# Eight staging tiles, a remade instruction order and paired attention steps in an attention and feed-forward kernel

### Which function is being tuned?

```python
q = k = v = heads(layernorm(x))
w = einsum('bhqd,bhkd->bhqk', q, k) / sqrt(64); w = causal(w)
x = x + layernorm(softmax(w) @ v)
h = gelu(layernorm(x) @ binarize(w1).T + b1)      # w1: 4096 x 1024
x = x + layernorm(h @ binarize(w2).T + b2)        # w2: 1024 x 4096
```

### What was edited?

There are eight staging tiles for turned w1 in place of two: the four `w1c` tiles and four parts of the second `xn2f` tile, each with a semaphore of its own. The plan's durations are changed: 0.08 us less for each VectorE event, ScalarE's exponential 0.1 + 0.82 us in place of 0.17 + 0.853, its sign events 1.95 and 0.92 us in place of 2.25 and 1.05, loads of weights 2.6 us apart in place of 2.2, and a sign event may be laid down with ScalarE up to 2.2 us ahead in place of 1.2. The last entry of `STAGE` is 60 in place of 0, which spreads the pieces of the seventh window past the last attention step. Where the plan has the exponentials of both earlier steps done, it lays down the scores of two steps and then the values of two. An exponential whose tile of probabilities is still to be read by a later event of values waits for that event, and otherwise for its scores as before.

```diff
@@ -45,8 +45,8 @@
 
 NB = 4
 NX = 4
-STAGE = (20, 20, 22, 22, 24, 24, 26, 0)
-LOAD_AT, LOAD, AHEAD = 12.0, 2.2, 0.6
+STAGE = (20, 20, 22, 22, 24, 24, 26, 60)
+LOAD_AT, LOAD, AHEAD, GATE = 12.0, 2.6, 0.6, 2.2
 
 
 def plan():
@@ -95,7 +95,7 @@
 
     def vector(at, cost):
         nonlocal dve
-        dve = max(dve, at) + cost
+        dve = max(dve, at) + cost - 0.08
         return dve
 
     def power(at):
@@ -156,6 +156,8 @@
                 continue
             if kind == "st" and w >= 2 and piece < 128 * (w - 2) + 64:
                 continue
+            if kind == "st" and w == 1 and turned < 32:
+                continue
             order.append(("t1", n) if kind == "ln1" else ("t2", w, n % 4))
             pe = max(pe, ready[t]) + 0.55
             uses[b] += 1
@@ -194,10 +196,10 @@
                 return True
         i = signed
         if i < 64:
-            if (turned >= i - (1 if i < 32 else 3) and LOAD_AT + LOAD * (i + 1) <= pe and act <= pe + 1.2
+            if (turned >= i - (1 if i < 32 else 3) and LOAD_AT + LOAD * (i + 1) <= pe and act <= pe + GATE
                     and (i % 2 or dve <= pe + 1.2)):
                 order.append(("w1a", i) if i < 32 else ("w2a", (i - 32) // 4, i % 4))
-                act = max(act, pe) + (2.25 if i % 2 else 1.05)
+                act = max(act, pe) + (1.95 if i % 2 else 0.92)
                 sign_done[i] = act + 0.1
                 if i % 2 == 0:
                     sign_done[i] = max(sign_done[i], vector(pe, 1.21) + 0.1)
@@ -303,7 +305,7 @@
 
     av_at, norm_done = 0, 0.0
 
-    def value(s):
+    def value(s, more=False):
         nonlocal pe, norm_done
         w, p, kc, c0 = steps[s]
         while s in masks:
@@ -312,23 +314,23 @@
         pe = max(pe, exp_done[s] + 0.1, mask_done.get(s, 0.0))
         if kc == 0:
             pe = max(pe, norm_done)
-        pe += 0.03 * 2 * (4 - c0 // P) + 0.1
+        pe += 0.03 * 2 * (4 - c0 // P) + (0.0 if more else 0.1)
         if kc == 4 * w + 3:
             order.append(("norm", w, p))
             norm_done = vector(pe + 0.2, 0.95) + 0.1
             if p == NP - 1:
                 normed[w] = norm_done
 
-    def step(s):
+    def step(s, more=False):
         nonlocal pe, act, table
         w, p, kc, c0 = steps[s]
         if s >= 2:
             pe = max(pe, exp_done[s - 2] + 0.1)
         order.append(("sc", s))
-        pe += 0.216 * (512 - c0) / 512 + 0.1
+        pe += 0.216 * (512 - c0) / 512 + (0.0 if more else 0.1)
         act = max(act, pe + 0.25) + (1.3 if table != "exp" else 0.0)
         table = "exp"
-        act += 0.17 + 0.853 * (512 - c0) / 512
+        act += 0.1 + 0.82 * (512 - c0) / 512
         exp_done[s] = act
         if kc >= 4 * w:
             masks.append(s)
@@ -350,9 +352,17 @@
         if can:
             step(s)
             sc_at += 1
+            two = (s >= 2 and s + 1 < NS and exp_done[s - 1] <= pe + 0.2 and kept(s - 1)
+                   and t1_done[steps[s + 1][0]] is not None and t1_done[steps[s + 1][0]] + 0.1 <= pe)
+            if two:
+                step(s + 1, True)
+                sc_at += 1
             if s >= 2:
                 value(s - 2)
                 av_at = s - 1
+            if two:
+                value(s - 1, True)
+                av_at = s
             continue
         if s == NS and av_at < NS and exp_done[av_at] <= pe + 0.1:
             value(av_at)
@@ -419,7 +429,7 @@
     g = at("g", [P, 32, 512], BF16, 0)
     hst = at("hst", [P, 8, 512], F32, 32768)
     o2 = [at(f"o2_{t}", [P, D], F32, 32768 + 4096 * t) for t in range(4)]
-    stg1 = [at(f"stg1_{i}", [P, 8, P], BF16, 2048 * i) for i in range(2)]
+    stg1 = w1c + [xn2f[1][:, 2 * i:2 * i + 2, :].rearrange("p a (b q) -> p (a b) q", q=P) for i in range(4)]
     sw1 = [at(f"sw1_{i}", [P, D], BF16, 4096 + 2048 * i) for i in range(2)]
     sw2_all = at("sw2", [P, 4 * D], BF16, 16384)
     sw2 = [sw2_all[:, D * i:D * (i + 1)] for i in range(4)]
@@ -442,6 +452,7 @@
             stored[i % 2] += 16
             VSTORE[n] = tuple(stored)
     NS = len(steps)
+    PLACE = {ev: i for i, ev in enumerate(order)}
 
 
     USE, uses, held = {}, [0, 0], None
@@ -521,7 +532,7 @@
     s_w1d = [sem(f"s_w1d{i}") for i in range(4)]
     s_w1s = sem("s_w1s")
     s_w1r = sem("s_w1r")
-    s_w1st = [sem(f"s_w1st{i}") for i in range(2)]
+    s_w1st = [sem(f"s_w1st{i}") for i in range(8)]
     s_w2d = [sem(f"s_w2d{i}") for i in range(4)]
     s_w2s = sem("s_w2s")
     s_w2r = sem("s_w2r")
@@ -658,14 +669,14 @@
                 if name == "sc":
                     s = ev[1]
                     c0 = steps[s][3]
-                    act.activation(PT[s % 3][:, :, c0:512], ps_s[s % 2][:, :, c0:512], AF.Exp,
-                                   bias=-SHIFT, scale=0.125
-                                   )._wait_ge(s_sc, s + 1).then_inc(s_exp, 1)
+                    exp = act.activation(PT[s % 3][:, :, c0:512], ps_s[s % 2][:, :, c0:512], AF.Exp,
+                                         bias=-SHIFT, scale=0.125).then_inc(s_exp, 1)
+                    if s >= 3 and PLACE[("av", s - 3)] > PLACE[ev]:
+                        exp._wait_ge(s_av, s - 2)
+                    else:
+                        exp._wait_ge(s_sc, s + 1)
                 elif name == "gelu":
                     w, b = ev[1:]
-                    if w == 0 and b == 0:
-                        for i in range(2):
-                            act.wait_ge(s_w1st[i], 16 * 16)
                     if w == 0 and b == 1:
                         drained(act, *[("w2t", 7, i) for i in range(4)])
                         act.wait_ge(s_w2r, 16)
@@ -800,6 +811,9 @@
                 elif name == "t2":
                     w, t = ev[1:]
                     b, u = USE[ev]
+                    if w == 1 and t == 0:
+                        for i in range(4, 8):
+                            dve.wait_ge(s_w1st[i], 16 * 4)
                     dve.tensor_copy(xn2f[w % 2][:, :, P * t:P * (t + 1)],
                                     ps_fb[b].rearrange("p (a q) -> p a q", q=P)
                                     )._wait_ge(s_full[b], u + 1).then_inc(s_free[b], 1)
@@ -845,9 +859,9 @@
                 elif name == "w1b":
                     hc = ev[1]
                     b, u = USE[ev]
-                    if hc >= 2:
-                        dve.wait_ge(s_w1st[hc % 2], 16 * (hc // 2))
-                    dve.tensor_copy(stg1[hc % 2].rearrange("p c q -> p (c q)"), ps_fb[b]
+                    if hc >= 8:
+                        dve.wait_ge(s_w1st[hc % 8], 16 * (hc // 8))
+                    dve.tensor_copy(stg1[hc % 8].rearrange("p c q -> p (c q)"), ps_fb[b]
                                     )._wait_ge(s_full[b], u + 1).then_inc(s_free[b], 1)
                 elif name == "w1a" and ev[1] % 2 == 0:
                     hc = ev[1]
@@ -948,7 +962,7 @@
                     hc = ev[1]
                     b, u = USE[ev]
                     pool.wait_ge(s_free[b], u + 1)
-                    pool.dma_start(out=scr_w1[hc], in_=stg1[hc % 2]).then_inc(s_w1st[hc % 2], 16)
+                    pool.dma_start(out=scr_w1[hc], in_=stg1[hc % 8]).then_inc(s_w1st[hc % 8], 16)
             for t in range(4):
                 pool.wait_ge(s_acc[t], 16 * NW)
             for t in range(4):
@@ -1040,8 +1054,8 @@
                     else:
                         load_w2raw(hc - 28)
                 elif name == "w1b" and ev[1] == 31:
-                    for i in range(2):
-                        sp.wait_ge(s_w1st[i], 16 * 16)
+                    for i in range(8):
+                        sp.wait_ge(s_w1st[i], 16 * 4)
                     for n in range(4):
                         load_w1c(n)
                 elif name == "w2a":
```

### What did one profiled run look like?

The page is one execution under the profiler, slowest core; times in us unless marked ns, Lnnn a source line. Parts: engine busy times, 40 slices in busy tenths (PEclk is TensorE's granted clock), DMA queues, the critical chain, the costliest instruction groups (busy, mean ns, idle before and its releaser), DMA issues.

```text
span 2077.0 us, 39016 instructions; the slowest of 8 cores (2036.0 to 2077.0 us)
## 1 busy us (share of the span) xinstructions
PE 1759.7 (85%) x15872; PEld 837.9 (40%) x15872; DVE 824.4 (40%) x1585; ACT 1344.3 (65%) x1402; POOL 229.6 (11%) x334
## 2 busy tenths in 40 slices
PE   1243587998998989978999999999999999998597
PEld 1232343443444434434444444444444444444243
DVE  2445873364355322623245331453221622212532
ACT  2346665436654776567866888768898789887020
POOL 1121100120011000300012000120000300000100
PEclk9965599999999999999999999999999999999799
DMA  9898767277536562655426554365532633321322
GB/s 192 193 222 263 264 161 147 57 154 128 142 85 151 128 129 60 143 116 137 113 63 180 126 125 97 85 159 135 130 83 68 168 117 112 79 72 45 109 84 41
DMA packets 145728, 262.82 MB, mean 127 GB/s; under 512 B 16656, under 2 KB 82192, under 8 KB 145552
## 3 DMA queue, kind: packets, MB, share of 16 engines
q1 hardware_dynamic: 120672, 171.05, 31.8%
q0 software_dynamic: 24880, 89.27, 20.0%
HBM read 202.46 MB, written 57.80 MB: 125 GB/s over the span
## 4 chain that ended last, share of the span: by engine, by line
PE 63%; DMA 14%; DVE 8%; issue 8%; ACT 7%; POOL 1%; SPq 0%; DVEq 0%; POOLq 0%; ACTq 0%
PE ps_f L626 18%; PE ps_av L575 16%; PE ps_s L554 14%; PE ps_f L614 13%; DMA w1c<-scr_w 6%; DMA scr_w<-stg 5%; ACT PT L661 3%; ACT g L674 3%; DVE stat L712 2%; DMA scr_v<-xn 1%; ACT L661 1%; ACT L674 1%; DVE y_win L743 1%; DVE xr L785 1%; PE ps_f L600 1%
## 5 line engine op out<-in xcount | busy, mean ns | idle before, releaser
L661 ACT ACTIVATE PT<-ps_s 128x1024 bf16<-128x1024 f32 (+3 forms) x1152 | 1052.4, 951 | 512.5 <-PE ps_s L554 510.5
L575 PE MATMUL ps_av<-vt,PT 128*128 128x65 bf16 x8448 | 469.0, 197 | 111.3 <-DVE PT L737 57.9
L614 PE MATMUL ps_f<-xn2f,w1c 128*128 128x512 bf16 x2048 | 510.7, 390 | 36.8 <-DMA w1c<-scr_w 33.1
L626 PE MATMUL ps_f<-w2r,g 128*128 128x512 bf16 x2048 | 502.0, 379 | 0.2 <-DVE o L829 0.2
L575 PEld LDWEIGHTS ps_av<-vt,PT 128*128 128x128 bf16 x8448 | 329.0, 99 | 364.0 <-issue 245.3
L820 DVE TENSOR_SCALAR hst<-ps_f,stat 128x512 f32<-128x512 f32 x256 | 206.9, 809 | 521.9 <-PE ps_f L614 453.3
L554 PE MATMUL ps_s<-kq,kt 64*128 64x512 bf16 x1792 | 355.5, 393 | 24.4 <-ACT PT L661 22.9
L614 PEld LDWEIGHTS ps_f<-xn2f,w1c 128*128 128x128 bf16 x2048 | 184.0, 100 | 225.0 <-issue 56.5
L626 PEld LDWEIGHTS ps_f<-w2r,g 128*128 128x128 bf16 x2048 | 176.8, 98 | 156.5 <-issue 0.5
L554 PEld LDWEIGHTS ps_s<-kq,kt 64*128 64x128 bf16 x1792 | 86.2, 93 | 269.0 <-issue 151.8
L829 DVE TENSOR_TENSOR o<-ps_f,b2b 128x512 f32<-128x512 f32 x64 | 44.2, 690 | 324.6 <-PE ps_f L626 324.6
(11 more groups left out here) (52 smaller groups left out, 901.9 us busy)
## 6 DMA issues: line engine op xcount, KB each, us to landing
w1c<-scr_w SPq DMA_DIRECT2D x256, 256.0 KB, 2.9
vt<-scr_v SPq DMA_DIRECT2D x288, 130.0 KB, 2.6
xr<-x_in POOLq DMA_DIRECT2D x60, 512.0 KB, 9.2
kt<-scr_k SPq DMA_DIRECT2D x224, 128.0 KB, 2.8
w1raw<-w_in SPq DMA_DIRECT2D x32, 512.0 KB, 10.0
w2raw<-w_in SPq DMA_DIRECT2D x32, 512.0 KB, 5.9
out<-xr POOLq DMA_DIRECT2D x32, 512.0 KB, 3.6
out<-o POOLq DMA_DIRECT2D x32, 512.0 KB, 6.0
```

The source lines that it names most:

```text
L575: mm = pe.matmul(ps_av[:, h, 66 * qb:66 * qb + 65], PT[s % 3][:, h, P * qb:P * (qb + 1)], vt[n % NB][:, kc % 4, 65 * h:65 * h + 65], start ...
L614: mm = pe.matmul(ps_f[b], w1c[chunk % 4][:, c, :], xn2f[w % 2][:, c, :], start=(c == 0), stop=(c == 7))
L626: mm = pe.matmul(ps_f[b], g[:, k, P * t:P * (t + 1)], w2r[:, k, 512 * dh:512 * (dh + 1)], start=(k == 0), stop=(k == 31))
L661: act.activation(PT[s % 3][:, :, c0:512], ps_s[s % 2][:, :, c0:512], AF.Exp, bias=-SHIFT, scale=0.125)._wait_ge(s_sc, s + 1).then_inc(s_ex ...
```

### How fast was the old version?

| | before |
|---|---|
| time, median of 2 | 2068.06 us (2067.49 to 2068.62) |
| profiled execution | 2078.5 us, span of its slowest core 2077.0 us |
| spans of the cores | 2036.0 to 2077.0 us |
| TensorE busy | 1759.7 us (85%) |
| ScalarE busy | 1344.3 us (65%) |
| VectorE busy | 824.4 us (40%) |
| moved by DMA | 262.82 MB |

### What was expected?

Weight preparation was taken to bound the preamble, TensorE the kernel after it. Terms of 25 us (preamble), 17 us (end) and 25 us (pairs) sum to 67 us, giving 2001 us, put at 2005 for slips; range 1972 to 2042 us.

### What happened to the run time?

The kernel now needs 3.8% less time.

The changed kernel takes 1996.79 us (median of 11), the kernel before on the same chip 2075.55 us (median of 10). The ratio of their times is 0.9623, 95% interval 0.9594 to 0.9651: faster by 3.8%, some 78 us. In some executions of nearly every kernel here one die, or both, shows a lower granted clock and takes longer; the times given are medians of all executions, the ratios compare the others alone.

The account below looks back on a forecast made before the run.

Parts of the forecast that it names:

- 25 us in the preamble: Preamble: eight staging tiles take the wait for stores out of VectorE's queue; 188 us to last w1 store become about 155; 25 us.
- 17 us at the end: Last window's layer norms: 27 kept pieces, 23 us, fill idle TensorE; attention, with ScalarE busy, can't shrink by all: 17 us.
- 25 us from pairs of steps: Attention steps: about 0.1 us lost per change of work, 250 of 1152 steps lead a pair; ScalarE holds some: 25 us.
- The strongest case against a gain: Whole kernel: preamble stays DMA-bound (0 to 5 us), TensorE's waits become ScalarE's; 2048 us; chance within 2% 0.21.
- the 15 us from the end: End of the kernel, within the strongest case against a gain: the tail alone gives 15 us.

### Why the prediction came near, and where it was wrong

The forecast was 2005 us from 2068, a ratio of 0.970; measured was 0.9623. Its sum was 25 us in the preamble, 17 us at the end and 25 us from pairs of steps. By parts of the kernel (means of the cores) 12, 1 and 56 us came. The total came near because misses cancelled, which is luck.

- **Main cause.** The gain of 78 us comes mostly from fewer changes between 64-row scores and 128-row work on TensorE, together with an order laid down with shorter assumed durations. Each crossing takes 0.10 us (from a feed-forward matmul to scores 0.312 us, to the next feed-forward matmul 0.216), and between the first exponential of window 2 and the last of all crossings fell from 2110 to 1160. Taking the pairs out of the changed kernel gave back 52 us of its time, 40 of them in this middle part. With all scores on 128 rows, which computes other scores and runs the two matmuls of a step one after the other, but has no crossing between row modes, the kernel before took 0.9967 of its time, and the extra 0.10 us was gone everywhere.
- **A pair of steps saves one or two changes, 250 of 1152 steps lead a pair, 25 us.** The price of 0.1 us was right, the count was not: the order has 515 pairs, 475 of them in the middle part, and a pair there saves two crossings. (By its own premises the sum is 25 to 50 us, not 25 to 45.) The term was mis-sized: in the changed kernel pairs are worth 52 us, not 25. That is less than the 95 us that 950 crossings make. Part of the difference can be seen on the slowest core: second scores that find their bank not yet free lose 32 us, and values wait 29.7 us for the normalisation (18.8 in the kernel without pairs). The rest I can't assign row by row.
- **The durations were not in the sum at all.** The kernel before with pairs alone took 0.9875 (0.9765 to 0.9985), with the two shorter attention durations as well 0.9712 (0.9647 to 0.9776), and its middle part went from 1474 to 1442 us, that of the changed kernel. Without pairs the changed kernel's middle is 16 us shorter than before. So the two changes seem to help each other; what the rows show of it is that values waited 45.9 us for the normalisation with pairs alone and 24.2 us with the durations added, and that crossings went from 1221 to 1160. The new duration of an exponential is the one that the trace shows from start to start: 0.921 us (0.1 + 0.82), where the old order reckoned with 1.023. The median distance of consecutive full exponentials in the middle part, 1.29 us before and 0.921 after, is no sign of the durations: it is 0.921 with pairs alone and 1.29 in the changed kernel without pairs. Durations alone, and each of the two by itself, were not tried.
- **25 us in the preamble, from eight staging tiles.** 12 us came (392.8 to 380.6 us up to window 2), half the term. The wait of the copies for their stores went away entirely, as said, but loads of w1 took its place: VectorE waited 24.1 us for them instead of 0.9, ScalarE's two sign events 55.4 instead of 33.0. The eight tiles alone gave a ratio of 0.9901 (0.985 to 0.9951), 10 to 31 us, but only 6.8 us up to window 2. Two readings were at fault. That a store takes 12 to 13 us holds for four in the chain of waits; the median of all 32 was 6.9 us. And the forecast let the transfers of the first 188 us go at 261 GB/s for 211, so that the last w1 store would come at about 155 us: from 100 to 150 us they reached 258, but over the whole 188 us the rate rose only from 214 to 229 GB/s with the DMA engines 96% busy, a load of w1 took 14.1 us to land instead of 10.0 (medians), and the last w1 store was issued at 175.6 us for 188.0. Which transfers set the pace of the preamble was not tried.
- **27 pieces are kept for the end, 17 us.** This step failed. The end took 162.6 us for 163.8. The formula for `STAGE` gives only the least number of pieces by a step; wherever a step can't go the plan lays one down anyway, so that 2 were left. And with 27 really held back, the ratio was 0.9654 (0.9596 to 0.9712), no better than 0.9623: the layer norms at the end keep VectorE busy for 27.3 us of 30, and with TensorE working through them (22.0 us of 30 for 5.6) the end was 3 us longer and not shorter. Attention in the last window became 6 us shorter for 22 us of pieces taken out; its last 48 us were two runs of exponentials back to back on ScalarE (20 in 18.45 us and 31 in 27.89).
- **The strongest case against a gain** was a preamble bound by DMA, TensorE's waits turned into ScalarE's, exponentials that wait for values, and 15 us from the end. The first came in part. Of the second, every other round in mid-kernel shows some, and the end of the last window when pieces are held back, but not enough to undo the gain. Exponentials waited only 4.4 us for values in the middle part, and the 15 us from the end did not come.
- **What is left between parts and whole.** The ratio of staging alone times that of pairs with durations, 0.9901 x 0.9712, is 0.962, that of the whole change. So the times don't call for a gain from `STAGE` or from the new pace of loads and signs; with intervals of 0.5 and 0.65 per cent either way, some 15 us of theirs can't be excluded. The last window is 6 us shorter in the changed kernel than with pairs and durations alone (289.1 us for 295.4), and windows 2 to 6 together are 8 us longer.

### What carries over to other kernels?

Where matmuls on half the rows alternate with matmuls on all of them, count the crossings and price one by the time from start to start in the trace: joining two of a kind may be worth more than any wait of TensorE that the profile lists, because the loss stands in it as busy time. An idle stretch of an engine is only worth filling if the filler leaves another stretch that this engine bounds: ask first what sets the length of both. And when a list of instructions is laid down from assumed durations, test a new rule together with truer durations, as the rule alone can show only part of its effect (26 us in the middle part for 40 here).

### What was unexpected of the hardware?

The record of a full exponential (128 x 1024) lasts 1.024 us, but the next one starts 0.921 us after its start where ScalarE waits for nothing (an estimate of its capacity from the records' length is too low by a tenth). The timeline of the changed kernel shows it, two of them in 1.94 us:

```profile
1503.50 1.94 ACT L672 ACTIVATE PT<-ps_s 128x1024 bf16<-128x1024 f32 x2
```

ScalarE: Activation LUTs in the Trainium skill, section What ACT_TABLE_LOAD costs, says that activations in a row overlap by about 93 ns; the trace roughly agrees, with 0.103 us.

Two score matmuls side by side on 64 rows each, with a crossing in and out, take TensorE as long per step as the same two one after the other on 128 rows without crossings: 0.67 and 0.68 us, at a granted clock of 1.00 in both.

In the kernel before with pairs and shorter durations, cores 6 and 7 took 184 and 185 us from the last exponential to the end, the other six 163 to 165. The granted clock of both was 0.81 there, while TensorE was busy nearly throughout. It is no mean of stretches at 1.2 and at 2.4 GHz: the clock record has one value, 0.8125, for 125 us, and core 7's is 0.81 in each of six stretches from 1893 to 2017 us. One of 50 us:

```profile
1950.00:2000.00 50.00, 50.00 (x192) 20.67 (x190) 10.81 (x21) 2.08 (x2) 2.88 (x4) 0.81 0.16 22
```

TensorE issued 192 matmuls in 50 us there, and in the changed kernel 141 in 30 us, which are 235 in 50; 192 is 0.82 of that:

```profile
1940.00:1970.00 30.00, 30.00 (x141) 13.61 (x139) 8.73 (x17) 0.00 (x0) 2.88 (x4) 1.00 0.22 36
```
